# The part of a transformer layer behind attention, rebuilt: expert inputs gathered by a slot table, experts in pairs, dense pieces between them

**Profile.** The page is one execution under the profiler, slowest core; times in us unless marked ns, Lnnn a source line. Parts: engine busy times, 40 slices in busy tenths (PEclk is TensorE's granted clock), DMA queues, the critical chain, the costliest instruction groups (busy, mean ns, idle before and its releaser), DMA issues.

```text
span 746.9 us, 21394 instructions
## 1 busy us (share of the span) xinstructions
PE 620.4 (83%) x6860; PEld 408.6 (55%) x6860; DVE 495.1 (66%) x1349; ACT 397.8 (53%) x837; POOL 388.1 (52%) x685
## 2 busy tenths in 40 slices
PE   1186989999999999999999999866898779879800
PEld 0033555666666666666666665534676557657600
DVE  7265767887888888888888886316869944222241
ACT  0104656776777767677777776725464225453300
POOL 7003455656666566565666656522233577734434
PEclk9989999999999999999999999977999889989955
DMA  2334453342332323333233331001121035335330
GB/s 62 82 106 113 118 147 88 79 100 70 93 80 75 95 73 89 80 75 94 75 87 81 81 83 34 18 8 36 47 81 43 29 94 150 98 99 150 94 86 27
DMA packets 99093, 60.14 MB, mean 81 GB/s; under 512 B 20775, under 2 KB 89243, under 8 KB 99025
## 3 DMA queue, kind: packets, MB, share of 16 engines
q1 hardware_dynamic: 97000, 55.78, 28.8%
q0 software_dynamic: 2048, 3.80, 1.6%
HBM read 32.05 MB, written 27.71 MB: 80 GB/s over the span
## 4 chain that ended last, share of the span: by engine, by line
PE 56%; DVE 12%; SPq 9%; issue 8%; POOL 7%; DMA 4%; ACT 2%; DVEq 0%; POOLq 0%; ACTq 0%
PE bank L776 11%; PE bank L740 8%; PE bank L791 8%; SPq L561 4%; PE bank L795 3%; PE bank L987 3%; PE bank L973 3%; PE bank L821 3%; PE bank L836 2%; SPq L546 2%; PE bank L844 2%; PE bank L753 2%; DMA stacked_parts<-parts 2%; PE bank L808 2%; PE bank L722 2%
## 5 line engine op out<-in xcount | busy, mean ns | idle before, releaser
L1592 POOL TENSOR_SCALAR_AFFINE_SELECT probs<-probs 128x256 f32<-128x256 f32 (+1 forms) x384 | 190.6, 502 | 182.2 <-ACT probs L1021 171.8
L1021 ACT ACTIVATE probs<-bank 128x512 f32<-128x512 f32 x384 | 215.6, 597 | 59.3 <-PE bank L776 59.0
L1251 DVE TENSOR_REDUCE row_max<-bank 128x2 f32<-128x512 f32 (+8 forms) x384 | 192.6, 549 | 42.4 <-PE bank L753 40.3
L776 PE MATMUL bank<-q_ring,KM 128*128 128x256 bf16 (+1 forms) x1024 | 143.6, 249 | 13.8 <-DMA q_ring<-shift_out 8.5
L776 PEld LDWEIGHTS bank<-q_ring,KM 128*128 128x128 bf16 x1024 | 70.3, 98 | 74.7 <-issue 34.5
L740 PE MATMUL bank<-KM,q_ring 128*32 128x512 bf16 (+6 forms) x1536 | 96.4, 339 | 11.5 <-DMA KM<-stacked_parts 7.3
L791 PE MATMUL bank<-probs,V 128*32 128x256 f32 x1024 | 82.0, 394 | 1.9 <-POOL probs L1592 1.9
L844 PE MATMUL bank<-x1T_all,fw 128*128 (+1 forms) x128 | 65.8, 662 | 3.8 <-ACT KM L1034 3.5
L903 PEld LDWEIGHTS bank<-fw,KM 128*128 128x128 f32 x512 | 60.2, 194 | 6.7 <-issue 4.8
L903 PE MATMUL bank<-fw,KM 128*128 128x128 f32 x512 | 61.8, 279 | 1.4 <-ACT KM L1034 1.4
L1112 ACT ACTIVATE y_out<-resid,minus_mean,rstd 128x128 f32<-128x128 f32 x64 | 26.3, 483 | 64.3 <-POOL minus_mean L1639 64.2
(11 more groups left out here) (179 smaller groups left out, 997.1 us busy)
## 6 DMA issues: line engine op xcount, KB each, us to landing
stacked_parts<-parts SPq DMA_DIRECT2D x128, 64.0 KB, 2.1
KM<-stacked_parts SPq DMA_DIRECT2D x128, 48.0 KB
q_ring<-stacked_parts SPq DMA_DIRECT2D x96, 48.0 KB
x_in<-in_L_attn_x SPq DMA_DIRECT2D x32, 128.0 KB, 2.2
stacked_parts<-parts SPq DMA_DIRECT2D x32, 128.0 KB, 2.0
x_rows<-x SPq DMA_DIRECT2D x32, 128.0 KB, 1.8
x_in<-x_rows SPq DMA_DIRECT2D x16, 256.0 KB, 2.8
out<-y_out SPq DMA_DIRECT2D x16, 256.0 KB, 2.4
```

Of the source, the lines that this page charges most:

```text
L776: mm = pe.matmul(score_ps[i % 2][:, h * width:(h + 1) * width], KM[b.mod][:, first + h, j, kb * P:(kb + 1) * P], QS[b.mod][:, j, kb * P:T] ...
L1021: act.activation(probs[:, i, :], score_ps[i % 2][:, :], ACT.Exp, scale=SCALE).then_inc(p_sb, 1)
L1251: reduced = dve.tensor_reduce(row_max[:, s, g0:g0 + count], max_ring[u % 2][:, at:at + count * keys].rearrange("p (g k) -> p g k", k=keys) ...
L1592: pool.affine_select(out=diag, in_=diag, pattern=[[0, heads], [1, P]], compare_op=ALU.is_ge, fill=0.0, base=0, channel_multiplier=-1).then ...
```

**Timings so far.**

- median of three runs: 749.05 us
- the profiled execution, its span: 748.63 us, 746.9 us
- TensorE busy, mean granted clock: 620.4 us (83%), 0.94
- VectorE, ScalarE, GpSimd busy: 495.1, 397.8, 388.1 us
- HBM traffic over the span: 80 GB/s
- share of the chain that ended last: PE 56%, DVE 12%, DMA issue queue 9%, GpSimd 7%

**Reference program.**

```python
xf = x.reshape(Tn, D)                        # 8192 tokens, D = 128
probs = jax.nn.softmax(xf @ Wr, axis=-1)     # 8 experts
scores, experts = jax.lax.top_k(probs, 2)
scores = scores / jnp.maximum(scores.sum(-1, keepdims=True), 1e-09)
y_fb = gelu(xf @ fw1 + fb1) @ fw2 + fb2      # dense fallback, 128 -> 512 -> 128
for e in range(8):                           # CAP = 320 tokens for each expert
    assign = experts == e
    w_e = jnp.where(assign, scores, 0.0).sum(-1)
    eligible = assign.any(-1) & ~fb_mask
    rank = jnp.cumsum(eligible.astype(jnp.int32)) - 1
    keep = eligible & (rank < CAP)
    overflow = eligible & ~keep
    fb_mask = fb_mask | overflow
    y = jnp.where(overflow[:, None], y_fb, y)
    idx = jnp.nonzero(keep, size=CAP, fill_value=0)[0]
    valid = jnp.arange(CAP) < keep.sum()
    h = gelu(xf[idx] @ W1[e] + b1[e])
    y = y.at[idx].add((h @ W2[e] + b2[e]) * (w_e[idx] * valid)[:, None])
out = layernorm(x + y)
```

**Patch.**

- The slots are no longer written to DRAM. A second round of one-hot products (`fill_slots`) makes a table of which token stands in each of the 2560 slots, and GpSimd gathers rows of `x1` by it (`read_inputs`), five groups of 128 for a pair of experts. The same table holds the places to which the experts' rows are scattered.
- Experts go in pairs through one transposed tile of 640 slots. Expert pieces and dense pieces alternate from dense step 11 on; two dense steps stand after the last expert.
- `hidden` goes through two PSUM banks in place of four, in pieces named one by one, and two dense steps begin in attention's drain. Ranking pieces stand between dense pieces, and each normalisation stands some Gelus behind its own step.
- The top-2 of the first 60 of 64 blocks of tokens is done in the drain. Counts accumulate in two banks with a prefix sum taken before the product. VectorE makes all the one-hot values.
- Kept rows are combined in pieces of 2, 3, 3 and 2 groups. The loops behind attention are unrolled.

```diff
-                sp.dma_start(xslot_dram[rows, :].rearrange("(p c) d -> p (c d)", p=P),
-                             empty_slots[:, :, :].rearrange("p c d -> p (c d)")).then_inc(xslot_zero, 16)
...
-            def load_inputs(h):
-                rows = xslot_rows[bass.ds(h.n, 1)].rearrange("o r d -> (o r) d")
-                sp.dma_start(xg[h.par][:, 0:FULL, :], rows[0:FULL * P, :].rearrange("(s p) d -> p s d", p=P)
-                             ).then_inc(xg_dma[h.par], 16)
-                sp.dma_start(xg[h.par][0:LAST_ROWS, FULL, :], rows[FULL * P:CAP, :]).then_inc(xg_dma[h.par], 16)
...
+            for n, (first, end) in enumerate(COMBINED):
                 for k in range(TOP_K):
-                    sp.dma_start(y_kept[k][:, groups, :], y_places[k, half]).then_inc(y_kept_dma[half], 16)
...
+            def hidden(m, *pieces):
+
+                for c in pieces:
+                    if m >= 1 or c >= 2:
+                        pe.wait_ge(gelu_sb, m * FC + (c - 1))
+                    pe.matmul(ff_hidden_bank[c % 2][:, :], fw1[:, c * P:(c + 1) * P], x1T_all[:, m * WIDE:(m + 1) * WIDE],
                               start=True, stop=True).then_inc(h_ps, 1)
...
+                if q[3] is None and q[4] is not None:
+                    hidden(0, 0)
...
+                if q[4] is None and q[5] is not None:
+                    hidden(0, 2, 3)
+                    hidden(1, 0)
...
+            def count(e):
+
+                pe.wait_ge(elig_sb, 2 * e + 1)
+                pe.matmul(rank_bank[e % 2][:, 0:NBLK], minus_later[:, :], eligible[e % 2][:, :], start=True, stop=False)
+                pe.wait_ge(elig_sb, 2 * e + 2)
+                pe.matmul(rank_bank[e % 2][:, 0:NBLK], ones_bf[:, :], reached_by[e % 2][:, :],
+                          start=False, stop=True).then_inc(count_ps, 1)
...
+            def fill_slots(k):
+
+                pe.wait_ge(slot_hot_sb, 2 * k + 2)
+                for i in range(k * KEPT_GROUPS, (k + 1) * KEPT_GROUPS):
+                    mm = pe.matmul(slot_bank[:, 0:SLOT_VALUES * ALL_SLOT_GROUPS], slot_row_hot[:, i, :],
+                                   slot_val_hot[:, i, :, :], start=(i == 0), stop=(i == TOP_K * KEPT_GROUPS - 1))
+                mm.then_inc(slot_ps, 1)
+            def transpose_inputs(e):
+
+                pair, odd = divmod(e, 2)
+                groups = range(3, PAIR_GROUPS) if odd else range(3)
+                pe.wait_ge(xg_dma[odd][pair % 2], (pair // 2 + 1) * 16 * len(groups))
+                if e == 0:
+                    pe.wait_ge(compact, 1)
+                else:
+                    pe.wait_ge(xgT_sb, e)
+                for s in groups:
+                    mm = pe.transpose(xgT_bank[:, (s - groups[0]) * P:(s - groups[0] + 1) * P], xg[pair % 2][:, s, :],
+                                      ident[:, :])
+                mm.then_inc(xgT_ps, 1)
+
+            def expert_hidden(e):
+
+                pe.wait_ge(xgT_sb, e + 1 if e % 2 else e + 2)
+                pe.wait_ge(w1_dma[e % 2], e // 2 * 16 + 16)
+                for c in range(FC):
+                    if e >= 1 or c >= 2:
+                        pe.wait_ge(eg_sb, e * FC + (c - 1))
+                    pe.matmul(expert_hidden_bank[c % 2][:, 0:CAP], w1[e % 2][:, c * P:(c + 1) * P],
+                              xgT[e // 2 % 2][:, e % 2 * CAP:(e % 2 + 1) * CAP], start=True, stop=True).then_inc(eh_ps, 1)
+
+            def expert_out(e):
+
+                pe.wait_ge(w2_dma[e % 2], e // 2 * 16 + 16)
+                pe.wait_ge(eg_sb, e * FC + FC)
+                if e == 0:
+                    pe.wait_ge(slot_step, SLOT_PARTS_READ)
+                else:
+                    pe.wait_ge(ye_sb, e * 2)
+                pieces = ((0, P, 0), (P, P, 0), (2 * P, HALF_ROW, 0)) if e % 2 == 0 else \
+                    ((0, HALF_ROW, HALF_ROW), (HALF_ROW, P, 0), (HALF_ROW + P, P, 0))
+                for n, (at, rows, to) in enumerate(pieces):
+                    for c in range(FC):
+                        mm = pe.matmul(expert_out_bank[to:to + rows, n * D:(n + 1) * D], heT[e % 2][:, c, at:at + rows],
+                                       w2[e % 2][:, c, :], start=(c == 0), stop=(c == FC - 1))
+                mm.then_inc(ey_ps, 1)
+
...
+            count(1)
+            hidden(2, 3)
+            ff_out(1, 0, 1)
+            count(2)
+            ff_out(1, 2, 3)
+            hidden(3, 0)
+            count(3)
+            hidden(3, 1, 2, 3)
+            count(4)
+            ff_out(2, 0, 1, 2)
+            count(5)
+            ff_out(2, 3)
...
+            ff_out(8, 0, 1)
+            fill_slots(0)
+            ff_out(8, 2, 3)
+            fill_slots(1)
+            hidden(10, 0, 1, 2, 3)
+            ff_out(9, 0, 1)
+            transpose_inputs(0)
+            ff_out(9, 2, 3)
+            transpose_inputs(1)
+            hidden(11, 0, 1)
+
+            expert_hidden(0)
+            hidden(11, 2, 3)
+            expert_out(0)
+            expert_hidden(1)
+            ff_out(10, 0, 1)
+            expert_out(1)
+            transpose_inputs(2)
+            ff_out(10, 2, 3)
+            transpose_inputs(3)
...
+            expert_hidden(6)
+            ff_out(13, 0, 1)
+            expert_out(6)
+            expert_hidden(7)
+            ff_out(13, 2, 3)
+            expert_out(7)
+            ff_out(14, 0, 1, 2, 3)
+            hidden(15, 0, 1, 2, 3)
+            ff_out(15, 0, 1, 2, 3)
...
+            gelu(11, 0, 1)
+            normalise(7)
+            expert_gelu(0)
+            gelu(11, 2, 3)
+            expert_gelu(1)
+            normalise(8)
+            gelu(12, 0, 1)
+            normalise(9)
+            gelu(12, 2, 3)
+            expert_gelu(2)
+            normalise(10)
+            expert_gelu(3)
+            gelu(13, 0, 1, 2, 3)
+            expert_gelu(4)
...
+                draining = q[3] is None and q[4] is not None
                 each(q, 5, aggregates)
                 each(q, 5, variance)
+                if draining:
+                    clear_path()
+                    relative_logits(early)
+                    first_candidates(early)
...
+            def rank_tokens(e):
+
+                at = e * RANK_STEPS
+                rank = rank_bank[e % 2][:, 0:NBLK]
+                dve.wait_ge(count_ps, e + 1)
+                dve.scalar_tensor_tensor(over[:, :], rank, float(CAP), eligible[e % 2][:, :], ALU.is_gt,
+                                         ALU.mult).then_inc(ranks, 1)
+                dve.wait_ge(ranks, at + 1)
+                dve.tensor_tensor(in_path[:, :], in_path[:, :], over[:, :], ALU.subtract).then_inc(ranks, 1)
+                dve.tensor_tensor(keep[:, :], eligible[e % 2][:, :], over[:, :], ALU.subtract).then_inc(ranks, 1)
+                dve.wait_ge(ranks, at + 3)
+                find_eligible(e + 1)
+                dve.scalar_tensor_tensor(slot_in[:, e, :], rank, float(e * CAP - 1), keep[:, :], ALU.add,
...
+            def hot_chunk(n):
                 blocks = slice(n * CHUNK, (n + 1) * CHUNK)
-                dve.wait_ge(hot_used, n + 1)
+                if n >= 2:
+                    dve.wait_ge(hot_used, n - 1)
                 dve.tensor_tensor(row_hot[n % 2][:, :, :],
                                   iota[:, :].rearrange("p (o r) -> p o r", o=1).to_broadcast([P, CHUNK, P]),
                                   row_no[:, blocks].rearrange("p (k o) -> p k o", o=1).to_broadcast([P, CHUNK, P]),
                                   ALU.is_equal).then_inc(row_sb, 1)
+            residual_sum(3)
+            hot_chunk(0)
+            hot_chunk(1)
+            residual_stats(3)
+            residual_aggregates(3)
+            residual_sum(4)
...
+            def hot_slots(k):
+                of = slice(k * groups, (k + 1) * groups)
+                dve.tensor_tensor(slot_row_hot[:, of, :],
+                                  iota[:, :].rearrange("p (o r) -> p o r", o=1).to_broadcast([P, groups, P]),
+                                  slot_row[:, of].rearrange("p (i o) -> p i o", o=1).to_broadcast([P, groups, P]),
+                                  ALU.is_equal).then_inc(slot_hot_sb, 1)
+                dve.tensor_tensor(slot_val_hot[:, of, :, :],
+                                  slot_vals[:, :, k, :].rearrange("p v (i o) -> p i v o", o=1).to_broadcast(
+                                      [P, groups, SLOT_VALUES, ALL_SLOT_GROUPS]),
+                                  slot_group_hot[:, of, :].rearrange("p i (o g) -> p i o g", o=1).to_broadcast(
+                                      [P, groups, SLOT_VALUES, ALL_SLOT_GROUPS]), ALU.mult).then_inc(slot_hot_sb, 1)
+
+            hot_slots(0)
+            hot_slots(1)
             dve.tensor_tensor(kept[:, 4:6, :], kept[:, 4:6, :], kept_parts[:, 11:13, :], ALU.add).then_inc(compact, 1)
...
+            def combine_rows(n):
+                first, end = COMBINED[n]
+                count, at = end - first, 4 * first
...
-            def fill(g):
-
```

(292 more changed lines are left out.)

876 lines of the change are left out of this document (392 added, 484 removed).

**Outcome.** New time over old: 0.9961, so close to no change.

The changed kernel takes 746.53 us (median of 20 runs, 742.78 to 749.75) where the kernel before takes 749.71 us (20 runs): ratio 0.9961, 95% interval 0.9946 to 0.9975. It is faster by 0.4%, not by the forecast 2.5%. The traces are of single executions, which took 748.63 us before and 745.28 us after.

A forecast was written before the change was run, and what follows sets the result against it. TensorE was taken to bound the time behind attention: 24.6 us of idle time won, less 2 us for the slot table and 6 us of new waits, about 17 us, plus 2 us from the combine: 749 - 17 - 2 = 730 us, range 719 to 743.

The forecast's parts named there:

- the forecast 2.5%: Whole kernel: 730 us predicted from 749 us, range 719 to 743 us.
- Direction: Whole kernel: faster by over 0.2% at 0.92, within 0.2% at 0.02, slower at 0.06.
- TensorE sets the time behind attention: Behind attention: TensorE bounds the time, busy 46.83 of 47 us in the last expert stretch.
- The same matmuls, and some 2 us for the slot table: Behind attention: no arithmetic goes, matmuls are regrouped in expert pairs; twenty small slot-table products add about 2 us.
- Its idle time of 24.6 us before the experts can be won, with 6 us of new waits given back: Before the experts: TensorE's 24.6 us of waits for routing and expert-input reload can be won, less 6 us new waits.
- a gain of 17 us: Up to the last matmul: net gain 24.6 - 2 - 6, about 17 us.
- The allowance for new waits: Behind attention: 6 us for VectorE's added one-hot and slot-table work and four fixed-order queues meeting piece by piece.
- 6.5 us from 500 to 510 us: Before the experts: TensorE idle time put down to routing and expert-input reload, part of the 24.6 us to win.
- 15.3 us from 590 to 660 us: Last 70 us before 660: TensorE idle time put down to routing and expert-input reload, part of the 24.6 us.
- The tail hardly shrinks: After the last matmul: 40 us of 747 hardly shrinks, as a dense step's ending replaces the last expert's scatter and reload.
- the finer combine: Tail: ten combined groups in four pieces instead of two save 2 us.
- The strongest way to slower: GpSimd's indirect DMAs and queued deviations delay normalisations, Gelus and TensorE by over 20 us, giving 757 us; slower 0.06.

The follow-up runs named there:

- the best kernel: Changed kernel with Gelus of step 15 ahead of normalisation 13, x1 loads ahead of stores, and first copy ahead of residual 8: 733.56 us, ratio 0.9784.
- both reorderings: Changed kernel with two edits together, Gelus of step 15 first, and loads ahead of stores with a copy ahead of a residual: 733.56 us, ratio 0.9784.

**Why the prediction was right on the side and wrong on the size.**

**The main cause.** The change gains only 0.4% because TensorE's idle time from 480 us to its last matmul is 34.8 us where it was 34.1 us. The routing (top-2, ranking, and the tables of kept tokens and of slots) did become earlier by far, but the waits came back further on: 14.5 in place of 9.8 us of idle time behind 600 us, most of it made by the order in which each engine's queue holds its work. Three of these orders, changed without changing one operation, gave 13.0 us: the Gelus of the last dense step put ahead of a normalisation, x1 loads put ahead of stores, and one copy put ahead of a residual took the changed kernel from 746.5 to 733.6 us. The first alone gave 741.7 us, the other two 738.8 us, the load order alone 742.0 us. Of the 34.8 us of idle time 8.4 us went with all three; TensorE's busy time fell by 2.1 us more at a higher clock, and counted from attention's last product its last matmul ends 13.2 us sooner.

**Direction: right.** Faster was forecast at 0.92.

**"TensorE sets the time behind attention": right.** With a wait of 4.0 us taken from it the kernel took 4.8 us less, and with two waits, together 6.3 us, taken from it 7.7 us less.

**"The same matmuls, and some 2 us for the slot table": right.** The 512 matmuls of `ff_out` took 63.3 us where they took 61.8 us, and the twenty products of the slot table 1.2 us.

**"Its idle time of 24.6 us before the experts can be won, with 6 us of new waits given back": the step that failed.** Of the idle time only 3.8 us in attention's drain and the first ranking (14.8 to 11.0 us) went. The stretch from 540 to 600 us kept 9.3 of 9.5 us. The compaction, in which one-hot products put the kept tokens' numbers together, came earlier as a whole, VectorE's first such product at 547.3 in place of 575.8 us, but TensorE, with its chunks at fixed places between dense pieces, still waited 7.5 us for VectorE there. Of these 3.5 us were again an order: VectorE's next chunk stood behind a residual that waited for ScalarE. During the other 4.0 us VectorE had no idle time to speak of. Behind 600 us a reload wait of 4.0 us ahead of the experts went, and in its place came three longer ones, beside smaller: 3.0 us for transposed expert inputs, whose copy stood on VectorE behind a residual; 3.3 us for the next ones, behind an x1 load that stood in the DMA queue behind a store; and 4.0 us for the Gelus of the last dense step, behind a normalisation. Up to the last matmul the forecast had a gain of 17 us and the two traces 2.8 us, or 0.5 us when counted from attention's last product; the medians of 20 runs differ by 3.2 us, and where these arise no run shows. The allowance for new waits had no row under it; it was a guess about queues that can be written down and followed. The 24.6 us weren't all the routing's either. Their 6.5 us from 500 to 510 us, put down to the routing, were waits for ScalarE at attention's end:

```profile
PE bank L836 <- ACT x1T L1071: 3.6, 1, 3.6
PE bank L830 <- ACT x L1063: 2.9, 1, 2.9
```

and 4.9 of the 15.3 us from 590 to 660 us were waits for Gelus.

**An early table is no gain in itself.** The first expert product starts at 606.1 in place of 658.9 us, and the last expert ends near 687 in place of 707.4 us. But TensorE has the same 16 dense steps to do, so only the microseconds in which it would have waited count; and two dense steps with their normalisations then stood behind the last scatters.

**"The tail hardly shrinks": right.** 38 us was forecast, 39.0 us measured, 39.5 us before. The dense step behind the experts took the place of the scatter of the last expert, and the finer combine, forecast to save 2 us, saved at most the 0.5 us.

**The strongest way to slower: the mechanism was there, at a smaller size.** Deviations queued behind scatters did hold back a normalisation, Gelus and TensorE, for 4.0 us at the end where over 20 us had been named, and a bias addition behind gathers held TensorE up for 3.0 us. The Trainium skill, Perfetto Trace Analysis, section "Tensor Engine Instruction (MATMUL, LD_WEIGHTS)", says that the execution queues of ScalarE, VectorE and GpSimd are strictly first in, first out; the trace agrees, with a Gelu of the changed kernel whose input was there at 692.5 us starting at 695.8 us, right behind the normalisation ahead of it.

**One part did pay.** With GpSimd making half the one-hot values again the kernel took 750.1 us, as before the change. In these places its products stand behind bias additions, so this shows that VectorE is the better engine for them as placed, by 3.2 to 3.5 us, and not that sharing can't pay.

**Still open.** In the best kernel 26.4 us of idle time stay, 8.4 us of them waits for one-hot values on VectorE. Whether other places for the eight chunks would take them away wasn't tried, nor whether VectorE's total work there sets the pace.

**What to carry to other kernels.**

Where four engines and a DMA queue run unrolled in a written order, sum the bounding engine's idle time by stretch before and after; if the sum stays, the change moved waits, and the next thing to try is another order. For each wait follow the chain to the instruction that stands in a queue for something it doesn't need itself: here a load behind a store whose data was late, a copy behind a residual, Gelus behind a normalisation. Delaying a normalisation to let Gelus go first also delays its store, and with it every load behind that store, as here. And count both sums from the same piece of work, not from the same microsecond: here attention's end alone lay 2.2 us apart in the two traces.

**What the runs showed of the hardware.**

Small GpSimd operations are several times longer beside a VectorE product of two SBUF operands. The product of 4 values a partition took 0.20 us at 591.5 us, while VectorE added with one operand in PSUM, and 1.07 us at 556.4 us, beside a value product. VectorE's value product took 1.24 us beside that small operation and 2.30 us beside GpSimd's bias addition. In the changed kernel's timeline, GpSimd first:

```profile
591.53 0.20 POOL L1871 TENSOR_TENSOR minus_mean<-minus_mean,rstd 128x4 f32<-128x4 f32 x1
...
556.42 1.07 POOL L1871 TENSOR_TENSOR minus_mean<-minus_mean,rstd 128x4 f32<-128x4 f32 x1
557.45 2.25 POOL L1875 TENSOR_TENSOR x_in<-x_in,fb 128x512 f32<-128x512 f32 x1
...
556.20 1.24 DVE L412 TENSOR_TENSOR val_hot<-val_parts,group_hot 128x1040 bf16<-128x1040 bf16 x1
...
558.50 2.30 DVE L412 TENSOR_TENSOR val_hot<-val_parts,group_hot 128x1040 bf16<-128x1040 bf16 x1
```

The Trainium skill, SBUF — State Buffer, section "Who interferes with whom", says that a VectorE instruction with two SBUF inputs contends with a GpSimd instruction that reads SBUF; the trace agrees with these numbers. VectorE can be held up too: in the kernel in which GpSimd made half the values again, VectorE's operation on 4 values a partition (L1508) took 1.83 us beside GpSimd's value product, at 556.5 us, and 0.17 us at 550.9 us.

Taking waits from TensorE can give back more than the waits, as its clock can be lower behind them. In the changed kernel the four passes of `hidden` ahead of the 4.0 us of waiting took 1.88 us and the four behind it 3.37 us, at a mean granted clock of 0.59 (696.5 to 700 us), where 1.00 is the 2.4 GHz level and 0.50 the 1.2 GHz level. With the Gelus first and no such wait all eight took 3.85 us. But the clock doesn't fall each time. With the load order alone a wait as long had four passes behind it that took 1.98 us, at 1.00:

```profile
691.20 1.98 PE L812 MATMUL bank<-x1T_all,fw 128*128 128x512 f32 x4 [3.82 <-ACT KM L1069]
```

With both reorderings the busy time behind 480 us fell from 189.8 to 187.7 us, while the mean granted clock of 600 to 660 us rose from 0.94 to 1.00, and that of the stretch from 660 us to the last matmul from 0.96 to 1.00.
